# Gate and up of four shared-expert tiles read the router's transposed rows

## The diff under test

Places 3 to 6 of ORDER are now the row tiles 12 to 15 (before, they were at places 3, 5, 6 and 8). For these four tiles there is no load of h2 rows, no x_transpose and no copy to xT; gate and up take xTr, the router's transposed rows, and wait for the router's copy instead. The router's copy of tiles 14 and 15 waits for the up projection of the tile whose buffer it overwrites. Their h2 rows are still stored, for the gathers of the routed stage. Waits that counted transposes count only those that remain, and the lists of y and h2 buffers follow the new order.

```diff
--- before.py
+++ after.py
@@ -186,15 +186,25 @@
     return merge(units[:cut], first) + merge(units[cut:], second)
 
 
-ORDER = (0, 1, 2, 12, 3, 13, 14, 4, 15, 5, 6, 7, 8, 9, 10, 11)
+ORDER = (0, 1, 2, 12, 13, 14, 15, 3, 4, 5, 6, 7, 8, 9, 10, 11)
 KEPT = 12
 H_AT = [((2, 3, 0, 1)[t % 4] if t < 8 else t % 2) for t in range(NT)]
-H_PREV = [[b for b in range(t) if H_AT[b] == H_AT[t]] for t in range(NT)]
 LOADED = [t for t in range(NT) if ORDER[t] < KEPT]
+H_PREV = [[b for b in LOADED if b < t and H_AT[b] == H_AT[t]] for t in range(NT)]
 Y_AT = {t: m % 3 for m, t in enumerate(LOADED)}
 Y_PREV = {t: [b for b in LOADED if b < t and Y_AT[b] == Y_AT[t]] for t in LOADED}
 Y_USES = [sum(Y_AT[t] == k for t in LOADED) for k in range(3)]
 PLACE = {8: 11, 11: 8}
+
+
+def kept(t):
+
+    return t < NT and ORDER[t] >= KEPT
+
+
+def turned(t):
+
+    return sum(not kept(b) for b in range(t + 1))
 
 
 def shared_tile(t, rest, sort):
@@ -211,9 +221,8 @@
         s.append(("lh", t + 4))
     if t < 4:
         s.append(("n", 12 + t))
-        s += [("lh", b) for b in range(8) if ORDER[b] == 12 + t]
     s += sort[:1]
-    if t + 1 < NT:
+    if t + 1 < NT and not kept(t + 1):
         s.append(("xt", t + 1))
     if 8 <= t + 3 < NT:
         s.append(("lh", t + 3))
@@ -584,6 +593,10 @@
 
             return xw[ORDER[t] % NX][:, :] if ORDER[t] >= KEPT else y_rows[Y_AT[t]]
 
+        def turned_rows(t):
+
+            return xTr[ORDER[t] % 2] if kept(t) else xT[t % 2]
+
         def xr_done(i):
 
             return (v_xr, i + 1) if i < KEPT else (a_xr, i - KEPT + 1)
@@ -657,7 +670,7 @@
                 def load_h2(t):
                     k, i = H_AT[t], ORDER[t]
                     if H_PREV[t]:
-                        sync.wait_ge(p_xt, H_PREV[t][-1] + 1)
+                        sync.wait_ge(p_xt, turned(H_PREV[t][-1]))
                     elif k < 2:
                         sync.wait_ge(p_pv, NU)
                     else:
@@ -795,7 +808,7 @@
                         else:
                             gpsimd.wait_ge(p_proj, 6 * ((k - 16) // 2 + 1))
                     elif k == 0:
-                        gpsimd.wait_ge(p_xt, 6)
+                        gpsimd.wait_ge(p_xt, 2)
                     elif k in (1, 9):
                         gpsimd.wait_ge(p_s, NU)
                     elif k in (2, 3):
@@ -841,7 +854,7 @@
                         gpsimd.wait_ge(v_tab, 1)
                         for k in range(2):
                             gpsimd.wait_ge(d_h2w[k], 16 * (NT // 2))
-                    gpsimd.wait_ge(p_xt, t - 1)
+                    gpsimd.wait_ge(p_xt, turned(t - 2))
                     gpsimd.indirect_dma_start(xg[:, t % 2, :], None, d_h2[:, :],
                                               bass.IndirectOffsetOnAxis(ap=idx_g[:, r:r + 1], axis=0)
                                               ).then_inc(d_xg[t % 2], 16)
@@ -1157,7 +1170,7 @@
                     for dc in range(NDC):
                         m = pe.transpose(psb[4][:, 128 * dc:128 * (dc + 1)], every_fourth(rows, dc), identb[:])
                     m.then_inc(p_xt, 1)
-                    freed[4] = (a_xt, t + 1)
+                    freed[4] = (a_xt, turned(t))
 
                 def expert_mm(t, dst, lhsT, k, start, stop):
 
@@ -1197,10 +1210,13 @@
                         pe.wait_ge(d_w7, 12 * 16)
                     if t >= NT:
                         load_place(t)
-                    pe.wait_ge(a_xt, t + 1)
+                    if kept(t):
+                        pe.wait_ge(a_xr, ORDER[t] - KEPT + 1)
+                    else:
+                        pe.wait_ge(a_xt, turned(t))
                     claim(0)
                     for dc in range(NDC):
-                        m = expert_mm(t, ps[0][:, :], xT[t % 2][:, dc, :], dc, dc == 0, dc == NDC - 1)
+                        m = expert_mm(t, ps[0][:, :], turned_rows(t)[:, dc, :], dc, dc == 0, dc == NDC - 1)
                     m.then_inc(p_g, 1)
                     freed[0] = (a_silu, t + 1)
 
@@ -1209,7 +1225,7 @@
                         pe.wait_ge(d_wm[1], 7 * 2 * 16)
                     claim(1)
                     for dc in range(NDC):
-                        m = expert_mm(t, ps[1][:, :], xT[t % 2][:, dc, :], 8 + dc, dc == 0, dc == NDC - 1)
+                        m = expert_mm(t, ps[1][:, :], turned_rows(t)[:, dc, :], 8 + dc, dc == 0, dc == NDC - 1)
                     m.then_inc(p_u, 1)
                     freed[1] = (v_act, t + 1)
 
@@ -1817,6 +1833,8 @@
                 def router_copy(i):
                     act.wait_ge(p_xr, i + 1)
                     act.wait_ge(p_rt, i - 1)
+                    if i >= KEPT + 2:
+                        act.wait_ge(p_u, ORDER.index(i - 2) + 1)
                     act.copy(xTr[i % 2][:].rearrange("p a b -> p (a b)"), psb[XB[("xr", i)]]).then_inc(a_xr, 1)
 
                 def hot_rows(q):
@@ -1826,7 +1844,7 @@
                                    scale=lane_c[:, 0:1]).then_inc(a_hot, 1)
 
                 def x_copy(t):
-                    act.wait_ge(p_xt, t + 1)
+                    act.wait_ge(p_xt, turned(t))
                     if t < 2:
                         act.wait_ge(p_pv, NU)
                     else:
```

## The program it belongs to

```python
h = _layernorm(x, axis=-1) * (1 + cb) + sb
xf = h.reshape(N, D)                                   # D = 1024, H = 512, E = 8
shared = silu(xf @ W_shared_gate) * (xf @ W_shared_up) @ W_shared_down
probs = softmax(xf @ W_g, axis=-1)
topk_scores, topk_idx = jax.lax.top_k(probs, 2)
...
routed = jnp.einsum('end,ne->nd', y, combine)
x = x + gb * (shared + routed)
```

## Where the time went without the edit

| | before |
|---|---|
| median of 3 runs | 740.05 us (737.72 to 780.61) |
| profiled execution | 737.25 us |
| span, slowest core (5) | 735.5 us; cores 725.3 to 735.5 |
| mean granted clock, core 5 | 0.916 |
| TensorE busy | 580.3 us, 79% |
| VectorE / ScalarE / GpSimd busy | 53% / 43% / 35% |
| chain that ended last | PE 54%, DMA 19%, issue 9%, DVE 8%, ACT 7% |

### Its profile

One profiled execution on the slowest core, in us unless ns is written; L12 is line 12 of the kernel. 1 busy time (PEld: TensorE's weight loads), 2 busy tenths in 40 slices (PEclk: granted clock), 3 DMA queues, 4 the chain that ended last, 5 costly groups with the idle time before them and its releaser, 6 DMA issues.

```text
span 735.5 us, 14676 instructions; the slowest of 8 cores (725.3 to 735.5 us)
## 1 busy us (share of the span) xinstructions
PE 580.3 (79%) x4115; PEld 278.0 (38%) x4115; DVE 389.0 (53%) x604; ACT 316.9 (43%) x427; POOL 258.7 (35%) x250
## 2 busy tenths in 40 slices
PE   0449586787887675777749999899999999899991
PEld 0445232232221221222325555445554455445550
DVE  7567687774455765777564566523333333333331
ACT  0161264666867374767314433233333333233330
POOL 3021523240200101212210025126666766676664
PEclk9998797896998797889888999999999999999997
DMA  8999999999999999869997886789998878788876
GB/s 211 237 297 334 228 210 198 208 236 231 225 191 116 173 209 263 243 178 275 213 195 195 238 211 205 201 286 154 171 167 142 133 127 130 128 132 133 135 119 86
DMA packets 53175, 142.80 MB, mean 194 GB/s; under 512 B 7184, under 2 KB 7664, under 8 KB 53040
## 3 DMA queue, kind: packets, MB, share of 16 engines
q0 software_dynamic: 26304, 62.42, 56.2%
q1 hardware_dynamic: 25488, 79.18, 34.0%
q10 hardware_dynamic: 1312, 0.28, 0.2%
HBM read 134.24 MB, written 45.09 MB: 244 GB/s over the span
## 4 chain that ended last, share of the span: by engine, by line
PE 54%; DMA 19%; issue 9%; DVE 8%; ACT 7%; POOL 1%; ACTq 1%; DVEq 0%; POOLq 0%; SPq 0%
PE sp L1169 16%; PE ps L1169 8%; PE sp L1165 6%; DMA wq_in<-wq 5%; DMA y<-yb,idx_s 4%; DMA h_rows<-h2o 4%; PE sp L1059 4%; ACT pT L1801 3%; PE ps L993 3%; PE ps L1165 3%; PE ps L1158 3%; PE ps L1083 3%; DMA wsd_in<-w_sd 2%; DMA xg<-h_rows,idx_g 2%; DVE acc L1319 2%
## 5 line engine op out<-in xcount | busy, mean ns | idle before, releaser
L1801 ACT ACTIVATE pT<-sp 128x1024 bf16<-128x1024 f32 (+3 forms) x160 | 134.2, 894 | 80.0 <-PE sp L1066 39.1
L1169 PE MATMUL sp<-w_q,xT 128*128 x624 | 148.6, 381 | 5.6 <-issue 3.9
L863 POOL DMA_INDIRECT y<-yb,idx_s x78 | 122.1, 1565 | 72.2 <-DMA y<-yb,idx_s 43.8
L1623 DVE TENSOR_TENSOR act_s<-sp,silu_s 128x512 bf16<-128x512 f32 x55 | 38.0, 692 | 154.7 <-PE sp L1169 130.4
L1848 ACT ACTIVATE silu_s<-sp 128x512 bf16<-128x512 f32 x55 | 32.8, 597 | 140.1 <-PE sp L1169 103.0
L1834 ACT COPY xT<-ps 128x1024 bf16<-128x1024 bf16 x55 | 55.5, 1010 | 84.6 <-PE ps L1158 84.6
L1169 PEld LDWEIGHTS sp<-w_q,xT 128*128 128x128 bf16 x624 | 59.5, 98 | 73.6 <-issue 20.6
L1059 PE MATMUL sp<-q_aug,k_aug 64*128 64x512 bf16 (+3 forms) x320 | 57.5, 398 | 23.2 <-ACT pT L1801 22.0
L1169 PE MATMUL ps<-w_q,actT 128*128 x312 | 73.7, 379 | 1.1 <-ACT actT L1840 1.1
L1642 DVE SCALAR_TENSOR_TENSOR yb<-ps,w_slot,gbv 128x512 f32<-128x512 f32 x78 | 58.6, 751 | 27.2 <-PE ps L1169 18.7
L1165 PE MATMUL sp<-w_q,xT 128*128 128x512 bf16 x256 | 62.1, 387 | 4.3 <-ACT xT L1834 4.1
(11 more groups left out here) (224 smaller groups left out, 791.6 us busy)
## 6 DMA issues: line engine op xcount, KB each, us to landing
wm<-wmod SPq DMA_DIRECT2D x48, 512.0 KB, 17.5
xr<-x SPq DMA_DIRECT2D x16, 512.0 KB, 23.9
xw<-x SPq DMA_DIRECT2D x16, 512.0 KB, 10.7
y<-xw SPq DMA_DIRECT2D x16, 512.0 KB, 8.9
w_q<-w_up POOLq DMA_DIRECT2D x14, 512.0 KB, 31.3
w_q<-w_gate POOLq DMA_DIRECT2D x14, 512.0 KB, 12.9
yb<-y SPq DMA_DIRECT2D x12, 512.0 KB, 6.8
y<-yb SPq DMA_DIRECT2D x12, 512.0 KB, 6.9
```

The source lines that it names most:

```text
L863: gpsimd.indirect_dma_start(dy_half[:, :], bass.IndirectOffsetOnAxis(ap=idx_s[:, dch, r:r + 1], axis=0), yb[:, r % 3, cols], None, compute ...
L1169: m = pe.matmul(dst, lhsT, w_q[k // 4][:, bass.ds(o, HE)], start=start, stop=stop)
L1623: vec.tensor_tensor(act_s[:], ps[1][:, :], silu_s[:], ALU.mult).then_inc(v_act, 1)
L1801: act.activation(pT[:, u % 4, :, 0:w], sp[u % 2][:, :, 0:w], ACT.Exp).then_inc(a_exp, 1)
```

## Measured

The kernel now needs 1.2% less time.

| | before | changed |
|---|---|---|
| median | 740.2 us (4 runs) | 731.78 us (726.13 to 733.56, 4 runs) |
| ratio | 1 | 0.9877, 95% interval 0.9845 to 0.991 |
| profiled execution | 737.25 us | 733.56 us |
| span, slowest core | 735.5 us (core 5) | 731.8 us (core 7) |
| all cores | 725.3 to 735.5 us | 716.1 to 731.8 us |

The ratio stands for 9.1 us less; 11.2 were forecast.

A forecast was written before the change was run, and what follows sets the result against it. The prediction took TensorE's in-order queue in the shared-expert stage as the bound: 10.8 us for the fourth tile plus 1.4 for the others, 12.2, less 1 for SyncE's queue; 740.05 - 11.2 = 729 us, range 723 to 736.

The forecast's parts named there:

- TensorE no longer waits for the fourth tile's rows to go to HBM and come back: Shared-expert stage, ahead of tile 12's transposes: TensorE's idle wait goes, giving back about 8.5 us.
- 10.8: Fourth tile in the shared-expert stage: 8.5 us for the wait, 1.0 for transposes, 1.3 for slow matmuls behind it.
- The sum of all four tiles, 12.2 us: TensorE's queue in the shared-expert stage: 10.8 us from the fourth tile plus 1.4 from the others.
- the other three tiles: Tiles 13 to 15 in the shared-expert stage: each gives back 0.45 us of transposes, 1.4 us together.
- 1 us for SyncE's queue: Six store-and-load rounds in a row, each about a tile long, delay last row loads up to 2 us; 1 deducted.
- The rival, too many bytes in too little time: Experiments' theory B: weights and rows crowd one stretch, slowing stores and loads, whoever waits; 731 to 733 us, no chance given.

The follow-up runs named there:

- chips B and C: The two chips of the follow-up experiments; the changed kernel, run again without edits, had ratios 0.9808 and 0.9854 to the kernel before in two sets of runs.

## Review

### Why the prediction was right, and which of its steps missed

The forecast was 729 us with a range of 723 to 736, against 740.05 before; 731.78 us were measured, ratio 0.9877 (0.9845 to 0.991), and 725.7 us (ratio 0.9854) in a later set of runs.

**The main cause of the gain: TensorE no longer waits for the fourth tile's rows to go to HBM and come back.** TensorE works its queue in order, and before the change it stood idle for 7.7 to 10.2 us (by core) ahead of the fourth tile's transposes. On core 5 the idle time was 8.52 us, the transposes took 1.02, and the eight matmuls behind them 3.23 instead of 1.89, at a granted clock of 0.54 in that stretch. After the change the same stretch has no idle time and a clock of 1.00. A kernel in which only the fourth tile reads the router's transposed rows, in the old order of tiles, shows this part by itself: the router matmuls of tile 15 came 39.2 us after the first gate matmul of the shared expert instead of 50.1. That is 10.9 us, where the prediction had summed 10.8.

**The sum of all four tiles, 12.2 us, was right.** The matmul of the slot ranks, at the eighth place and behind all the transposes that the change removes, came 12.6 us earlier (54.5 against 67.1 us after the first gate matmul, mean of eight cores), and 12.9 and 12.7 in two later traces on chips B and C.

**But the other three tiles were mis-sized when told apart: 1.4 us by their transposes.** With the fourth tile alone changed, the rank matmul came only 8.4 us earlier and the ratio was 0.9891. So the other three tiles and their new places are worth about 4.2 us there. On the slowest core of that run TensorE waited 4.02 us for tile 14's rows, stored and loaded in 11.36 and 5.70 us, and then ran slowly again. The long wait before it had hidden this second one. In the whole change that trip is gone as well, so the wait had no tile among the four to move to. The prediction did not ask this; that its total came out in spite of it was luck.

**The step that missed: 1 us for SyncE's queue.** The prediction saw that six loads of y rows instead of four would stand right behind the y store they wait for, and took each such round to last about as long as a tile, from a wait of 6.8 us behind the store issued at 452.89 us. On the same core, 5, of the kernel before, the next store goes out 8.0 us after that one:

```profile
460.92 0.34 SPq L680 DMA_DIRECT2D y<-yb  x1
```

The round was already longer than the wait inside it. In the changed kernel the six y stores from about 415 us on followed each other every 8.2 us in the first trace and every 7.7 in the trace on chip B (means of eight cores), against 6.6 on that chip once the y loads stood one tile later. Single stores took up to 11 us (10.93, 8.62 and 6.24 us one after the other on the slowest core). The queue goes in order, so the h2 rows of the following tiles and the late weights went out behind them. Between the rank matmul and the first routed gate, 7.2 of the 12.6 us were lost again in the first trace, which is of the slowest of four executions, and 4.2 and 3.9 us in the traces on chips B and C.

With the y loads placed one tile later, the time from the first gate matmul to the first routed one (the stage) shrank from 116.4 to 112.7 us on chip B, 12.4 us below the 125.1 of before. The mean of the eight cores' spans fell by 4.0 us (718.94 to 714.97, averaged over 6 and 5 executions), the slowest core's median by 2.4 (725.7 to 723.3), which is within the intervals. In all, the four traces that have the rounds show stages of 115.9 to 119.7 us, the three without them 112.5 to 112.7. The same edit on the kernel before took 1.4 us off the mean of the spans (729.86 to 728.43) and left the stage at 125.2 us. So up to 1.4 of the 4.0 us may be had in either kernel; the rest appears only with the change. Before it, these waits had slack: TensorE waited once for h2 rows on six of eight cores, ahead of the fourth tile, and the change used that slack up.

How the 3.7 us of the stage arise is shown in part. TensorE's waits for h2 rows fell from 3.2 to 1.7 us (mean of eight cores). The larger part, 2.5 us, lies between the gather's issue and the first routed gate. There, in this pair of traces, the late weights went out 5.3 us ahead of the gather on every core with the y loads later, and at most 2.6 us ahead without. That the gather is shorter for this reason is not shown: no run moved the late weights alone, and with only the fourth tile changed two cores with the same 5.3 us still took 10.6 and 10.9 us.

**How near the total came is partly luck.** The prediction kept 11.2 us; the mean of the spans fell by 10.9 and 11.0 us on chips B and C, the ratio of the first comparison stands for 9.1. But the stage kept 5.4, 8.7 and 8.7 us in the three traces of the changed kernel, so a deduction too small by 3 to 6 us was partly made up elsewhere. In the traces on chips B and C the first gate matmul comes 2.0 to 2.4 us earlier than in the trace of before (347.7 and 348.1 against 350.1 us); whether that is the change or the execution stays open, as the kernel before was not traced there.

**The rival, too many bytes in too little time, has a smaller share.** Spacing three weight loads shortened the first store to 7.59 us, yet left the ratio at 0.9865 and the stage at 115.9 us. In the changed kernel the DMA engines moved 196 GB/s in this stretch, with the rounds taken out 241 to 249 GB/s. Between the rank matmul and the gather there is a share: the later y loads alone left 50.2 and 50.4 us there, together with the spaced weights 48.9, as before the change (48.7). The gather then took 9.1 us instead of 8.2 and 8.6, and the stage was 112.5 to 112.7 us either way. What remains open is why a 512 KB store takes 6 us in one round and 11 in another; no run varied that by itself.

The Trainium skill, "DMA: Bandwidth & Descriptors", Anatomy of one DMA — SWDGE (gpsimd) path, states that semaphore waits happen in the issuing sequencer and not in the DMA engines; the trace agrees, with SyncE's queue silent from 422.26 to 429.72 us until a store has landed. The same section's fit, measured on DMAs that GpSimd issues, is 2 us plus bytes at 436 GB/s, which gives an estimate of 3.2 us for 512 KB. These stores, issued by SyncE, took 6.2 to 10.9 us beside other traffic, and the measurement decides.

### What to carry to other kernels

When a wait is taken off an in-order engine, look for the next round trip behind it: the old wait may have hidden it, and a queue that had slack may lose it. Where a buffer's store and its reload stand side by side in one in-order DMA queue, try the reload a step later, so that other transfers aren't held up by its wait. Size such a round from one store to the next, not by the wait inside it. Judge such an edit by milestones and spans of all cores: here the slowest core's time moved by less than its interval where the mean of eight showed 4.0 us.

### What the runs showed that was not expected

- Placing the y loads one tile later is worth 4.0 us of the mean span after the change and 1.4 us before it, though the waits it removes from SyncE's queue there were 14.7 to 23.7 us per core.
- The opening gather, from its issue to the first routed gate, took 9.3 us before, 10.3 to 11.2 in three traces of the changed kernel and 8.2 to 8.6 with later y loads. What else goes out at its time is a likely cause, but no run varied it alone.
- DMA engines can be under-used in a stage that looks DMA-bound: 0.72 busy at 196 GB/s with the rounds, 0.83 at 241 to 249 GB/s without, on core 5.
